# Freeing ring slots by the weighted values, telling a landed group one gather sooner, and moving the run table's steps to the next block, in a graph-network kernel

**Trace summary.** How to read it: one execution, slowest core, us unless ns; L and a number is a source line. 1 busy time by engine, 2 the same in 40 slices (tenths; PEclk the granted TensorE clock), 3 DMA queues, 4 the chain that set the end, 5 groups by cost and what they waited for, 6 DMA issues and landing times. The chain is left out here.

```text
span 2938.9 us, 67436 instructions
## 1 busy us (share of the span) xinstructions
PE 2184.7 (74%) x14142; PEld 1668.4 (57%) x14143; DVE 1898.8 (65%) x7116; ACT 664.5 (23%) x1204; POOL 1729.3 (59%) x1777
## 2 busy tenths in 40 slices
PE   0288989889898888886799757666666666666658
PEld 0155555555555555555699646555555565555547
DVE  7577777777777777756556646555555555555555
ACT  0323332323333232331000112111121121111210
POOL 0277777777777777750001166677766777777622
PEclk6599999999999999995799656555555555555558
DMA  1244554545455454552100123333333333333320
GB/s 33 69 124 130 143 142 129 143 128 143 130 142 141 131 142 128 142 113 60 31 1 2 34 64 77 76 81 80 78 78 77 83 80 78 82 78 78 77 46 12
DMA packets 433015, 264.84 MB, mean 90 GB/s; under 512 B 342821, under 2 KB 384660, under 8 KB 432948
## 3 DMA queue, kind: packets, MB, share of 16 engines
q0 software_dynamic: 68544, 171.40, 22.8%
q1 hardware_dynamic: 294418, 50.75, 9.1%
q10 hardware_dynamic: 69986, 41.88, 4.8%
HBM read 227.37 MB, written 15.97 MB: 83 GB/s over the span
## 5 line engine op out<-in xcount | busy, mean ns | idle before, releaser
L941 POOL DMA_INDIRECT edges_rows<-table,edges_idx x888 | 879.3, 990 | 303.3 <-issue 215.8
L2183 POOL DMA_INDIRECT all_arena<-table_kv,edges_idx x810 | 786.4, 971 | 337.5 <-issue 223.7
L1119 PE MATMUL edges_radial_ps<-edges_rows,edges_into_w 128*128 x1776 | 462.0, 396 | 101.2 <-SPq L958 74.8
L2395 PE MATMUL edges_acc<-edges_values,edges_into 128*128 128x136 f32 x1848 | 484.9, 429 | 7.4 <-DMA edges_values<-in_edge_attr 6.2
L1028 DVE TENSOR_SCALAR edges_cell<-first_ramp,first_strip_key,first_key 128x400 bf16<-128x400 f16 x1184 | 451.7, 381 | 0.0
L1119 PEld LDWEIGHTS edges_radial_ps<-edges_rows,edges_into_w 128*128 128x128 f32 x1776 | 319.3, 190 | 229.2 <-issue 188.9
L2365 PE MATMUL edges_t_ps<-all_ident,edges_into 128*128 128x128 bf16 x930 | 148.4, 293 | 374.3 <-DVE edges_into L2260 373.5
L2395 PEld LDWEIGHTS edges_acc<-edges_values,edges_into 128*128 128x128 f32 x1848 | 403.6, 307 | 26.9 <-DVE edges_values L2287 11.7
L1027 DVE TENSOR_SCALAR edges_low<-first_places,first_src_low 128x128 bf16<-128x128 bf16 x1184 | 337.2, 285 | 0.0
L2270 DVE COPY edges_idx<-all_arena x308 | 58.8, 191 | 414.9 <-POOLq L2188 272.8
L2365 PEld LDWEIGHTS edges_t_ps<-all_ident,edges_into 128*128 128x128 bf16 x930 | 72.9, 122 | 413.5 <-DVE edges_into L2260 400.5
(11 more groups left out here) (392 smaller groups left out, 2489.4 us busy)
## 6 DMA issues: line engine op xcount, KB each, us to landing
edges_values<-in_edge_attr SPq DMA_DIRECT2D x924, 32.0 KB
all_arena<-all_arena ACTq DMA_DIRECT2D x50, 400.0 KB
edges_rows<-table,edges_idx POOLq DMA_INDIRECT x888
all_arena<-in_edge_attr ACTq DMA_DIRECT2D x51, 256.0 KB, 3.8
all_arena<-table_kv,edges_idx POOLq DMA_INDIRECT x810
edges_bias<-bias_kept SPq DMA_DIRECT2D x308, 12.0 KB
bias_kept<-edges_bias_out ACTq DMA_DIRECT2D x52, 64.0 KB
radial<-edges_radial_out ACTq DMA_DIRECT2D x25, 130.0 KB
```

The lines of the kernel that those rows point to most:

```text
L941: pool.indirect_dma_start(rows[:, n, :], None, table0, bass.IndirectOffsetOnAxis(ap=idx[:, n:n + 1], axis=0)).then_inc(s_rows[g], 16)
L1119: last = nc.tensor.matmul(radial_ps[:, 0:ROW0], into_w[:, h, j, :], rows[:, bass.ds(slot + h * G + j, 1), :].squeeze(1), start=False, stop ...
L2183: pool.indirect_dma_start(rows[:, n, :], None, table_kv, bass.IndirectOffsetOnAxis(ap=idx[:, n:n + 1], axis=0)).then_inc(s_rows[g], 16)
L2395: last = nc.tensor.matmul(acc[:, 0:2 * F + H2], into[:, g, j, :], values[:, h, j, :], start=False, stop=True, skip_group_check=True)
```

**Starting point.**

- time, median of three runs: 2940.53 us (2938.42 to 2942.13)
- time of the profiled execution: 2940.61 us
- its span in the profile: 2938.9 us
- busy in the span: TensorE matmul, VectorE, GpSimd, ScalarE: 2184.7, 1898.8, 1729.3, 664.5 us
- gathers of the attention stage (GpSimd), 810: 786.4 us busy, 971 ns each, 337.5 us idle before them
- first and last start of these gathers: 1703.6 and 2824.6 us

**Task.**

```python
def attention(x, src, dst, edge_attr, WQ, bQ, WK, bK, WV, bV, WO, bO, We1, be1, We2, be2):   # 8 heads of 8
    Q, K, V = x @ WQ + bQ, x @ WK + bK, x @ WV + bV
    bias = silu(edge_attr @ We1 + be1) @ We2 + be2
    scores = sum(Q[dst] * K[src], per head) / sqrt(8) + bias
    alpha = softmax of scores over the edges of one dst
    return segment_sum(alpha * V[src], dst) @ WO + bO

def last_layer(x, edge_attr_64, src, dst):
    return segment_sum(x[src] + x[dst] + edge_attr_64, dst)

x = layernorm(x + distance_attention(x))    # L0
x = layernorm(x + three_conv_rounds(x))     # L1
x = layernorm(x + attention(x))             # L2
x = layernorm(x + last_layer(x))            # L3
```

**Change tried.** Three parts. The run table's steps, and the buffers that they use, move from the first block of the setup to the block behind it, ahead of its wait for its loads (the steps themselves are the same). In the attention loop GpSimd waits on `s_m`, raised by VectorE when the values of a visit are weighted, and no longer on `s_half`, raised by TensorE when the visit's matmuls are done; the weighted values lie in a buffer of their own, and the matmuls do not read the ring. And the telling of a landed group, which stood behind all three gathers of the following group, stands ahead of the third of them.

```diff
@@ -531,6 +531,15 @@
             with Borrowed(nc, "setup", flat) as ph:
                 x_in = ph.sb("x_in", [P, NW, F])
                 lens = ph.sb("lens", [P, TT])
+                win = ph.sb("win", [P, 8, NW])
+                win_i = ph.sb("win_i", [P, 3, NW], I32)
+                ends_g = ph.sb("ends_g", [P, 2, NW])
+                ends_i = ph.sb("ends_i", [P, 2, NW], I32)
+                before_g = ph.sb("before_g", [P, NW])
+                again_g = ph.sb("again_g", [P, 2, NW])
+                fresh = ph.sb("fresh", [P, 4, NW])
+                run_f = ph.sb("run_f", [P, 6, NW + 2])
+                run_i = ph.sb("run_i", [P, 6, NW + 2], I32)
                 with Borrowed(nc, "strips", flat, ph.at) as pt:
                     FULL = TILES // P * P
                     REST = TILES - FULL - 1
...
-                            step(dve.tensor_copy(ends_g[:, 0, :], win[:, 0, :]))
...
-                            step(dve.tensor_tensor(runs[0:1, :, :], run_i[0:1, 0:3, :], run_i[0:1, 3:6, :], ALU.bitwise_or))
...
@@ -807,6 +767,45 @@
                     @block.vector
                     def _(dve):
                         step = Chain(dve, s_ch)
+                        step(dve.tensor_copy(ends_g[:, 0, :], win[:, 0, :]))
+                        step(dve.scalar_tensor_tensor(ends_g[:, 1, :], win[:, 1, :], -1.0, win[:, 0, :], ALU.add, ALU.add))
+                        step(dve.tensor_scalar(ends_g[:, :, :], ends_g[:, :, :], float(THIRD), None, ALU.mult))
+                        step(dve.tensor_copy(ends_i[:, :, :], ends_g[:, :, :]))
+                        step(dve.tensor_scalar(ends_i[:, :, :], ends_i[:, :, :], THIRD_BIT, None, ALU.logical_shift_right))
+                        step(dve.tensor_copy(ends_g[:, :, :], ends_i[:, :, :]))
+                        g_lo, g_hi = ends_g[:, 0, :], ends_g[:, 1, :]
+                        step(dve.tensor_scalar(g_hi, g_hi, float(RUN - 1), None, ALU.max))
...
+                        step(dve.tensor_scalar(run_i[:, 3:6, :], run_i[:, 3:6, :], RUN_BIT, None, ALU.logical_shift_left))
+                        step(dve.tensor_tensor(runs[0:1, :, :], run_i[0:1, 0:3, :], run_i[0:1, 3:6, :], ALU.bitwise_or))
                         dve.wait_ge(s_ld, 96)
                         for n in range(2):
                             step(dve.tensor_tensor(prod[:, :, :], w_proj[:, :, :], score[:, n].rearrange("p (h f) -> p h f", f=F), ALU.mult))
@@ -2177,8 +2176,10 @@
                             pool.iota(starts[:, :], [[P, NW + 1]], base=0, channel_multiplier=0,
                                       allow_small_or_imprecise_dtypes=True).then_inc(s_init, 1)
 
-                            def gather(g):
+                            def gather(g, times=None):
                                 for j in range(G):
+                                    if j == G - 1 and times is not None:
+                                        tell_landed((g - 1) % RUN, times)
                                     n = G * g + j
                                     pool.indirect_dma_start(rows[:, n, :], None, table_kv,
                                                             bass.IndirectOffsetOnAxis(ap=idx[:, n:n + 1], axis=0)).then_inc(s_rows[g], 16)
@@ -2194,7 +2195,7 @@
                             pool.reg_mov(at, 0)
                             pool.wait_ge(s_idx, RUN)
                             gather(0)
-                            gather(1)
+                            gather(1, 1)
                             with pool.Fori(0, turns) as i:
                                 w = in_range(pool.snap(at), 0, NW, "windows")
                                 _, again = run_words(pool, 2, w, (MOST_VISITS, MOST_VISITS))
@@ -2202,15 +2203,13 @@
                                 more = not_below(pool, pool.snap(again_next - again), 0)
                                 at_once(pool, again, there, more)
                                 for n in range(2, 2 + RUN):
-                                    tell_landed((n - 2) % RUN, i + 1)
                                     passed = is_less(pool, there, 4 * i + n - 2)
-                                    pool.wait_ge(s_half, 4 * i + n + 1 + again + passed * more)
+                                    pool.wait_ge(s_m, 4 * i + n + 1 + again + passed * more)
                                     pool.sem_inc(s_seen, 1)
-                                    gather(n % RUN)
+                                    gather(n % RUN, i + 1 + (n - 1) // RUN)
                                 passed = is_less(pool, there, 4 * i + 4)
                                 pool.reg_alu(at, at, pool.to_reg(passed), ALU.add)
-                            for g in range(2):
-                                tell_landed(g, turns + 1)
+                            tell_landed(1, turns + 1)
 
                         @block.sync
                         def _(sp):
```

More of the change, by code:

```diff
@@ L551, in build @@
                     above = pt.sb("above", [P, NW, MOST_TURNS])
-                    win = pt.sb("win", [P, 8, NW])
                     half = pt.sb("half", [P, 4, HW])
@@ L557, in build @@
                     rlo_i = pt.sb("rlo_i", [P, HW + 1], I32)
[L558 to L565, removed]
                     nil = pt.sb("nil", [P, TURN, H2])
@@ L718, in _ @@
                             step(dve.tensor_copy(visits[0:1, 1, :], win_i[0:1, 1, :]))
-                            step(dve.tensor_copy(ends_g[:, 0, :], win[:, 0, :]))
-                            step(dve.scalar_tensor_tensor(ends_g[:, 1, :], win[:, 1, :], -1.0, win[:, 0, :], ALU.add, ALU.add))
-                            step(dve.tensor_scalar(ends_g[:, :, :], ends_g[:, :, :], float(THIRD), None, ALU.mult))
-                            step(dve.tensor_copy(ends_i[:, :, :], ends_g[:, :, :]))
@@ L724, in _ @@
[L724 to L756, removed]
@@ L757, in _ @@
-                            step(dve.tensor_scalar(run_i[:, 3:6, :], run_i[:, 3:6, :], RUN_BIT, None, ALU.logical_shift_left))
-                            step(dve.tensor_tensor(runs[0:1, :, :], run_i[0:1, 0:3, :], run_i[0:1, 3:6, :], ALU.bitwise_or))
                         @block.tensor
@@ new lines, in _ @@
+                        step(dve.tensor_copy(ends_g[:, :, :], ends_i[:, :, :]))
+                        g_lo, g_hi = ends_g[:, 0, :], ends_g[:, 1, :]
+                        step(dve.tensor_scalar(g_hi, g_hi, float(RUN - 1), None, ALU.max))
+                        step(dve.scalar_tensor_tensor(g_lo, g_hi, float(1 - RUN), g_lo, ALU.add, ALU.min))
+                        step(dve.memset(before_g[:, 0:1], float(-GROUPS)))
+                        step(dve.tensor_copy(before_g[:, 1:NW], ends_g[:, 1, 0:NW - 1]))
@@ new lines, in _ @@
+                        step(dve.tensor_tensor(again_g[:, 0, :], g_hi, before_g[:, :], ALU.subtract))
+                        step(dve.tensor_tensor(again_g[:, 1, :], g_lo, before_g[:, :], ALU.is_equal))
+                        reused = again_g[:, 0, :]
+                        step(dve.scalar_tensor_tensor(reused, again_g[:, 0, :], float(RUN), again_g[:, 1, :], ALU.is_ge, ALU.mult))
+                        step(dve.tensor_tensor(g_lo, g_lo, reused, ALU.add))
+                        first_new, new, passes, others = g_lo, fresh[:, 0, :], fresh[:, 1, :], fresh[:, 2, :]
@@ new lines, in _ @@
+                        step(dve.scalar_tensor_tensor(new, g_hi, 1.0, first_new, ALU.add, ALU.subtract))
+                        step(dve.scalar_tensor_tensor(passes, new, float(RUN - 1), reused, ALU.add, ALU.add))
+                        step(dve.tensor_copy(ends_i[:, 0, :], passes))
+                        step(dve.tensor_scalar(ends_i[:, 0, :], ends_i[:, 0, :], 2, None, ALU.logical_shift_right))
+                        step(dve.tensor_copy(passes, ends_i[:, 0, :]))
+                        step(dve.scalar_tensor_tensor(others, passes, float(RUN), new, ALU.mult, ALU.subtract))
@@ new lines, in _ @@
+                        step(dve.memset(run_f[:, :, :], 0.0))
+                        step(dve.memset(run_f[:, 1, NW:NW + 2], float(FRONT)))
+                        step(dve.memset(run_f[:, 2, NW + 1:NW + 2], float((1 << RUN_BIT) - 1)))
+                        step(dve.memset(fresh[:, 3, :], 1.0))
+                        ones_w = fresh[:, 3, :]
+                        step(dve.tensor_tensor_scan(run_f[:, 3, 0:NW], ones_w, passes, 0.0, ALU.mult, ALU.add))
+                        step(dve.tensor_copy(run_f[:, 0, 1:NW + 1], run_f[:, 3, 0:NW]))
@@ new lines, in _ @@
+                        step(dve.tensor_scalar(run_f[:, 1, 0:NW], g_hi, float(G), float(FRONT + G), ALU.mult, ALU.add))
+                        step(dve.scalar_tensor_tensor(run_f[:, 1, 0:NW], passes, float(-FRONT), run_f[:, 1, 0:NW], ALU.mult, ALU.add))
+                        step(dve.tensor_scalar(run_f[:, 4, 0:NW], first_new, float(G), None, ALU.mult))
+                        step(dve.tensor_tensor_scan(run_f[:, 2, 1:NW + 1], ones_w, new, 0.0, ALU.mult, ALU.add))
```

(5 more changed lines are left out.)

**After the run.** Run time went up by 1.0%.

The change makes the kernel slower: 2970.87 us against 2941.33 us, a ratio of 1.0103 (95% interval 1.0086 to 1.0121). The setup and the sooner freeing of the ring's slots gave back about what was expected of them; the gathers lost more than both to gaps that the profile puts down to nothing.

The account below looks back on a forecast made before the run. The prediction took GpSimd's gathers to set the attention stage's pace, and VectorE to work alone in the setup. It summed 2940.5 - 7.3 - 43 + 3 = 2893 us, between 2878 and 2918.

Parts of the forecast that it names:

- The setup: Setup: run table's steps, moved into the next block, lie inside the longer wait for its loads; 7.3 us saved.
- Freeing the slots by the weighted values: Attention stage: waiting for weighted values frees slots 1.77 us sooner; 24 waits, one per window, at 1.8 us save 43 us.
- The sooner telling: Attention stage: third gather, issued behind the telling, is ready about when the second ends; 3 us charged for late landings.
- The rival that the prediction named: Attention stage: landing holds third gather back 0.4 us in 270 groups, 108 us lost, about 2998 us; slower given 0.06.

**Why the prediction was wrong.**

The prediction was 2893 us, between 2878 and 2918, and faster; the kernel took 2970.87 us. Of the three terms that it added to the time before, two came out near their size; the third, 3 us for the sooner telling, was in truth about 84 us.

**The setup was sized right.** The prediction put 7.3 us on moving the run table's steps under the wait for the next block's loads. The first instruction behind the loads came 7.9 us sooner, at 69.50 us instead of 77.39.

**Freeing the slots by the weighted values: the total was right, in part by luck.** The prediction counted 24 ring waits (waits for a free slot), one for each window, that get 1.8 us shorter each, 43 us. With the telling put back behind the third gather and the sooner freeing kept, the stage of the gathers went from 1121.0 to 1078.3 us, 42.7 us less, and the kernel took 2886.81 us. But the gaps ahead of the gathers gave only 33 us of this, 1.4 us for each of 24 waits; the other 10.0 us came from shorter gathers, which the prediction did not have and no run explains.

**The sooner telling is where it failed.** "Telling" is GpSimd's wait for a group's three gathers to land and the raising of `s_landed` behind it. The prediction reasoned that the landing is told while the second gather of the next group runs, so that a third gather issued behind the telling is ready in time, and charged 3 us. For the third gather this was nearly right: its idle time rose from 84.0 to 95.3 us over 270 groups. The step left out what stands behind the telling in GpSimd's program at each turn of its loop, one turn for four groups and 67 in all: a branch, two loads of table words into registers and arithmetic on them. The program runs ahead of the gathers that it has issued: before the change GpSimd told a landing at 2208.6 us, while the gather in front of the telling in the program started only at 2209.56. There the turn's work lay between the third gather and the telling, and was done ahead of the landing: its first load started 2.42 us ahead of the start of the last group's third gather (median of the 67 turns), under gathers already issued, and cost nothing. With the telling ahead of the third gather, the turn's work can begin only when the former group has landed, about at the start of the last group's second gather; its first load starts 0.02 us behind the start of the third gather. From the telling to the next turn's first gather it is then 3.89 us (median). The second and third gather cover about 2 x 1.25 us of that, so the first gather comes about 1.4 us late: its median gap is 1.74 us, where the ordinary one is 0.30. So GpSimd, which sets the pace of the stage, stood idle at every turn: the gaps ahead of the first gathers of the 67 turns grew from 36.5 to 114.4 us.

**The main cause, shown.** It is the turn's register work behind the wait for a landing. With nothing but the two loads and their register steps moved ahead of the wait, and all three parts of the change kept, the gaps at the turns fell from 114.4 to 23.4 us, 91.0 / 67 = 1.36 us a turn, and the kernel took 2890.23 us, inside the predicted range. With the telling put back behind the third gather everywhere, these gaps were 29.8 us: the difference to 114.4, 84.6 us, is the whole loss of the stage, 1162.8 - 1078.3 = 84.5 us; what the other places lost (10.8 us ahead of third gathers, 5.3 us of longer gathers) and won (15.7 us ahead of the other first gathers) cancels out. With only the telling at the turn put back, and three of four tellings left ahead of the third gather, the kernel took 2897.24 us. With the sooner telling alone and the old freeing it took 2995.8 us, so the freeing has no part in the loss. In the change the turn's work takes 2.18 us from the branch to its last step; the two loads, at 284 to 304 ns each, are about 0.58 us of it, and the rest is the branch, register arithmetic and the gaps between them. The page "DMA: Bandwidth & Descriptors" of the Trainium skill (section Latency and other measured facts) gives a floor of about 600 ns for a `tensor_load`. The trace lists these loads as TENSOR_LOAD at half of that, so the page's figure does not hold for them, and the measurement decides.

**The rival that the prediction named was the wrong one.** It priced a third gather held back by 0.4 us in each of the 270 groups, 108 us. The size was of the right order, 84.5 us in the stage, but it lay at one place in every four groups and ahead of another gather: that the size was near is an accident, and nothing in the prediction would have told where to mend it.

**What the sooner telling could have won.** Nothing that shows. The landing comes only about when the second gather of the next group starts, so moving the telling ahead of the third gather brings hardly any news sooner. GpSimd told it 0.08 to 0.10 us after that start before the change and 0.00 to 0.03 us after it in the change (medians, groups in the middle of a turn). Only in the last group of a turn was there something to win: 0.51 us after that start before, where the telling had stood behind the turn's work, and 0.04 us with the change. Three of four tellings moved ahead left the kernel 10.4 us slower (2897.24 against 2886.81) than none moved, with 9.0 us more idle time ahead of third gathers.

**What the waits gave back among themselves.** The sooner freeing is worth 42.7 us of the stage with the telling behind the third gather, and 1185.5 - 1162.8 = 22.7 us with the telling ahead of it. The likely reason, not tried by itself, is that gathers that come later fill the ring less often: with the sooner telling and the old freeing, the waits for the matmul had already shrunk from 96.5 to 70.3 us.

**What to carry to other kernels.**

When a wait is moved up in an engine's program, ask what stands behind it. Here GpSimd did its loop turns, table loads and register arithmetic for nothing as long as gathers issued ahead covered them, and lost 1.4 us a turn when a wait stood in front of the last of these gathers; the profile showed the loss as "issue", without a releaser. Sort the gaps of the engine that sets the pace by their place in the loop; a gap at one place in every turn points at the turn, not at the wait that was moved. Before telling somebody sooner, look up when the thing told of happens.

**What the runs showed of the hardware that was not expected.**

In each of the kernels that tell a landed group ahead of the next group's third gather, some third gathers start late, up to 3.2 us, with nothing shown that they wait for. The largest, over 1.2 us, stand at the groups 37, 72, 107, 142, 177, 212 and 247 counted from 0, every 35 groups or 105 gathers, whatever the time between (in one of the kernels, the one with only the telling at the turn put back, the one at 177 is missing). One of them in the change:

```profile
2151.91 0.94 POOL L2184 DMA_INDIRECT all_arena<-table_kv,edges_idx  x1 [0.30 <-issue]
2152.31 0.17 DVE L2269 COPY edges_idx<-all_arena  x1 [2.78 <-POOLq L2189]
2155.31 0.94 POOL L2184 DMA_INDIRECT all_arena<-table_kv,edges_idx  x1 [2.45 <-issue]
```

The landing had been told by 2152.31, so it is not the landing that held the third gather, but something in the issue of the gather itself. GpSimd's sequencer shows it: in the change, from a telling to the next step of the program, with only the third gather's issue between, it is 0.55 us as a rule and 3.11 us at each of these seven groups. The same delay is there in the kernels with all tellings behind the third gather, where the gathers issued ahead mostly hide it. Before the change, the three issues of the last group of a turn hold the sequencer for 1.49 to 1.51 us, but for 4.06 and 4.05 us at the groups 37 and 177, which are the two of the seven that are last in a turn. Third gathers over 0.4 us late show there only at the groups 37 and 212 (gaps of 1.31 and 0.93 us), the two whose first gather had just waited for the ring, 4.56 and 2.87 us. The 177 that is missing fits this: that kernel has no telling ahead of the third gather in the last group of a turn. With the sooner telling these late issues are most of the 9 to 18 us by which third gathers lost. What comes every 105 gathers was not tried, and stays open.
